# Writing out GpSimd's edge program and moving the zeroing of the grids

## What was changed

GpSimd's loop over turns becomes a program written out for the 160 tiles; row numbers are read from the whole-program tiles, and `rows_of` with its copies is gone. In each tile the scatter stands between the two gathers. The DMAs that zero the tables move, unchanged, from SyncE's part of the first normalisation to its part of the first layer's projection, ahead of the stores of the projected rows.

```diff
-def normalise(nc, m, src, dst, eps, ..., ahead=None, clear=False, onto=None):
+def normalise(nc, m, src, dst, eps, ..., ahead=None, onto=None):
...
-                if clear:
-                    for table in (m.grid, m.grid1, m.tokens):
-                        ...
-                            sp.dma_start(to, m.zeros[...]).then_inc(m.c["zeros_out"].sem, 16)
...
-    def run(self, columns, logs=None):
+    def clear_tables(self, sp):
+        m = self.m
+        for table in (m.grid, m.grid1, m.tokens):
+            table = table.rearrange("(p r) h -> p (r h)", p=P)
+            n = max(n for n in range(1, m.zeros.shape[1] + 1) if table.shape[1] % n == 0)
+            for k in range(0, table.shape[1], 8 * n):
+                to = table[:, k:min(k + 8 * n, table.shape[1])].rearrange("p (r n) -> p r n", n=n)
+                sp.dma_start(to, m.zeros[:, 0:n].unsqueeze(1).to_broadcast(list(to.shape))).then_inc(m.c["zeros_out"].sem, 16)
+                m.clearing += 1
+
+    def run(self, columns, logs=None, clear=False):
...
                 if not self.started:
                     self.start(sp)
+                if clear:
+                    self.clear_tables(sp)
...
-        SCATTER = 5
+        LAG = 5
...
-                def after(counter, n):
-                    pool.wait_ge(counter.sem, n)
-                    pool.sem_inc(waited.sem, 1)
-
-                def turn(i, parity, first=False, last=False):
-                    if not last:
-                        cols = bass.ds(i * U, U)
-                        nc.gpsimd.tensor_copy(rows_of[:, parity, 0], m.from_row[:, cols])
-                        ...
-                    for j in range(U):
-                        ...
+                def gather(n, to, table, row):
+                    j = n % U
+                    nc.gpsimd.indirect_dma_start(
+                        out=to[:, j], out_offset=None, in_=table,
+                        in_offset=bass.IndirectOffsetOnAxis(ap=row[:, n:n + 1], axis=0)).then_inc(landed[j].sem, 16)
+
+                def scatter(n):
+                    pool.wait_ge(scored.sem, scored.at(n + 1))
+                    if n:
+                        pool.wait_ge(scattered.sem, scattered.at(16 * n))
+                    nc.gpsimd.indirect_dma_start(
+                        out=grid, out_offset=bass.IndirectOffsetOnAxis(ap=m.cell[:, n:n + 1], axis=0),
+                        in_=score[:, n % U], in_offset=None).then_inc(scattered.sem, 16)
...
-                turn(0, 0, first=True)
-                with pool.Fori(0, TURNS // 2 - 1) as i:
-                    turn(2 * i + 1, 1)
-                    turn(2 * i + 2, 0)
-                turn(TURNS - 1, 1)
-                turn(TURNS, 0, last=True)
+                for n in range(ET + LAG):
+                    if n < ET:
+                        gather(n, source_rows, from_dram, m.from_row)
+                    if n >= LAG:
+                        scatter(n - LAG)
+                    if n < ET:
+                        gather(n, target_rows, to_dram, m.to_row)
...
-                normalise(nc, m, m.X, m.H, m.eps5, turned=m.HT, ahead=projection, clear=True)
+                normalise(nc, m, m.X, m.H, m.eps5, turned=m.HT, ahead=projection)
...
-                    projection.run(m.HT)
+                    projection.run(m.HT, clear=(layer == 0))
```

More of the change, by code:

```diff
@@ L264, in log_counts, with normalise @@
         logs.close()
-def normalise(nc, m, src, dst, eps, scale=None, shift=None, turned=None, ahead=None, clear=False, onto=None):
+def normalise(nc, m, src, dst, eps, scale=None, shift=None, turned=None, ahead=None, onto=None):
     with ExitStack() as ctx:
@@ L656, in edge_scores @@
         params = m.c["params"]
-        rows_of = sb("rows_of", [P, 2, 3, U], U32)
         source_rows = sb("source_rows", [P, U, W], F32)
@@ L673, in edge_scores @@
         scored, scattered = m.c["score_ready"], m.c["scattered"]
-        waited, copied = m.c["waited"], m.c["copied"]
         to_ready, from_ready, hots_used, counted, emptied = (
@@ L688, in _ @@
             def _(pool):
-                def after(counter, n):
-                    pool.wait_ge(counter.sem, n)
-                    pool.sem_inc(waited.sem, 1)
-                def turn(i, parity, first=False, last=False):
-                    if not last:
-                        cols = bass.ds(i * U, U)
-                        nc.gpsimd.tensor_copy(rows_of[:, parity, 0], m.from_row[:, cols])
-                        nc.gpsimd.tensor_copy(rows_of[:, parity, 1], m.to_row[:, cols])
-                        nc.gpsimd.tensor_copy(rows_of[:, parity, 2], m.cell[:, cols]).then_inc(copied.sem, 1)
-                        after(copied, copied.at(i + 1))
-                    for j in range(U):
[L704 to L716, removed]
@@ L850, in edge_scores @@
             c.close(32 * TURNS)
-        scored.close(ET), scattered.close(16 * ET), copied.close(TURNS), far.close(2 * C * ET)
+        scattered.close(16 * ET)
+        scored.close(ET), far.close(2 * C * ET)
         to_ready.close(C * ET), from_ready.close(C * ET), hots_used.close(C * ET), counted.close(C), emptied.close(len(saves))
```

## The program it belongs to

```python
def gatv2(x, src, dst, Ws, bs, Wd, bd, attn):
    H, D = attn.shape
    fs = (x @ Ws + bs).reshape(-1, H, D)
    fd = (x @ Wd + bd).reshape(-1, H, D)
    e = jax.nn.leaky_relu(fs[src] + fd[dst], 0.2)
    logits = jnp.einsum('ehd,hd->eh', e, attn)
    m = jax.ops.segment_max(logits, dst, num_segments=N)
    ex = jnp.exp(logits - m[dst])
    denom = jax.ops.segment_sum(ex, dst, num_segments=N)
    alpha = ex / denom[dst]
    out = jax.ops.segment_sum(alpha[:, :, None] * fs[src], dst, num_segments=N)
    return jax.nn.elu(out)
h = gatv2(x, src, dst, W1s, b1s, W1d, b1d, attn1).reshape(N, DIM)
h = layer_norm(h + x, ln1_w, ln1_b)
out = gatv2(h, src, dst, Wos, bos, Wod, bod, attno).reshape(N, DIM)
return layer_norm(out, lno_w, lno_b)
```

## Where the time went without the edit

| | before |
|---|---|
| median of 3 runs | 4295.67 us (4295.15 to 4302.76) |
| the profiled execution's own time | 4286.48 us |
| its span | 4284.8 us |
| first edge phase, GpSimd's first gather | at 189.00 us |
| busy: PE / DVE / ACT / POOL | 3106.5 / 1781.5 / 1276.6 / 1262.7 us |
| granted TensorE clock, mean | 0.849 |

### Profiler output for the unedited kernel

How to read it: one execution, slowest core, us unless ns; L and a number is a source line. 1 busy time by engine, 2 the same in 40 slices (tenths; PEclk the granted TensorE clock), 3 DMA queues, 4 the chain that set the end, 5 groups by cost and what they waited for, 6 DMA issues and landing times. The chain is left out here.

```text
span 4284.8 us, 46087 instructions
## 1 busy us (share of the span) xinstructions
PE 3106.5 (73%) x13923; PEld 1912.8 (45%) x13923; DVE 1781.5 (42%) x3617; ACT 1276.6 (30%) x2024; POOL 1262.7 (29%) x1270
## 2 busy tenths in 40 slices
PE   0855556536877878754587849789769997879995
PEld 0422223225444444432456425675445554556663
DVE  2377777748245555555447251651220002211111
ACT  0133333325166666641025010650204400000000
POOL 0177777720157777650115000420100000000001
PEclk7976776768989999887789969899879998979998
DMA  7366666643366666752521010110115401035632
GB/s 279 108 188 192 189 185 184 185 171 122 108 199 196 199 196 203 216 154 93 163 98 45 20 61 22 38 58 22 46 54 172 151 1 67 1 144 189 232 119 73
DMA packets 155377, 550.79 MB, mean 129 GB/s; under 512 B 44306, under 2 KB 46738, under 8 KB 149492
## 3 DMA queue, kind: packets, MB, share of 16 engines
q0 software_dynamic: 66864, 275.66, 22.1%
q1 hardware_dynamic: 88388, 273.44, 18.1%
HBM read 558.38 MB, written 61.41 MB: 145 GB/s over the span
## 5 line engine op out<-in xcount | busy, mean ns | idle before, releaser
L811 PE MATMUL psum<-from_hot,to_hot 128*128 128x512 bf16 x2400 | 848.1, 447 | 472.3 <-DVE from_hot L746 458.0
L811 PEld LDWEIGHTS psum<-from_hot,to_hot 128*128 128x128 bf16 x2400 | 266.2, 111 | 907.2 <-issue 556.9
L559 PE MATMUL psum<-weights,HT 128*128 128x384 f32 (+7 forms) x1800 | 567.8, 477 | 74.7 <-DVEq L583 59.4
L798 ACT ACTIVATE to_hot<-distance,ones 128x640 bf16<-128x640 f16 x480 | 397.3, 828 | 681.1 <-PE psum L813 673.6
L813 PE MATMUL psum<-from_hot,to_hot 128*128 128x128 bf16 x2400 | 587.3, 245 | 0.0
L740 DVE TENSOR_TENSOR summed<-source_rows,target_rows 128x776 f32<-128x776 f32 (+1 forms) x320 | 308.6, 964 | 494.6 <-DMA target_rows<-to_rows,rows_of 493.6
L559 PEld LDWEIGHTS psum<-weights,HT 128*128 128x128 f32 x1800 | 338.4, 202 | 302.6 <-issue 114.1
L795 ACT ACTIVATE distance<-iota,minus_to 128x640 f16<-128x640 f16 x480 | 390.0, 812 | 228.6 <-PEq L522 228.6
L714 POOL DMA_INDIRECT grid<-score,rows_of x320 | 341.3, 1067 | 234.4 <-DMA grid<-score,rows_of 124.6
L905 POOL TENSOR_SCALAR sum_t<-broad,scores 128x640 f32<-128x640 f32 x95 | 181.6, 1919 | 734.6 <-POOLq L1443 633.5
L706 POOL DMA_INDIRECT source_rows<-from_rows,rows_of x320 | 324.3, 1013 | 117.3 <-issue 76.8
(11 more groups left out here) (358 smaller groups left out, 3877.5 us busy)
## 6 DMA issues: line engine op xcount, KB each, us to landing
gate<-in_L_ffn_w_gate SPq DMA_DIRECT2D x18, 2304.0 KB, 9.0
up<-in_L_ffn_w_up SPq DMA_DIRECT2D x18, 2304.0 KB, 14.7
down<-in_L_ffn_w_down SPq DMA_DIRECT2D x18, 2304.0 KB, 19.7
wl<-in_L_ffn_Wl SPq DMA_DIRECT2D x16, 1536.0 KB, 6.9
weights<-in_L_gnn_W SPq DMA_DIRECT2D x8, 2304.0 KB
log_t<-log_counts SPq DMA_DIRECT2D x50, 320.0 KB, 3.2
weights_turned<-in_L_gnn_W_turned SPq DMA_DIRECT2D x36, 384.0 KB, 4.0
grid<-zeros SPq DMA_DIRECT2D x4, 3200.0 KB, 27.2
```

Of the source, the lines that this page charges most:

```text
L559: ins = nc.tensor.matmul(m.psum[:, 3 * (u % 2) + c, 0:hi - lo], columns[:, k, t * P:(t + 1) * P], weights[:, j % 2, k, lo:hi], start=(k == ...
L798: nc.scalar.activation(to_hot[:, j % HOTS], distance[:, j % 2], ACT.Relu, bias=m.ones[:, 0:1], scale=-1.0).then_inc(to_ready.sem, 1)
L811: nc.tensor.matmul(wide(t), rows, from_hot[:, slot, 0:512], start=first, stop=last)
```

## Measured

Faster: a run takes 1.1% less time than it did.

The kernel after took 4247.11 us (median of 4, 4242.69 to 4257.06), the kernel before 4295.41 us in the same comparison: ratio 0.9892, interval 0.9864 to 0.9919, or 48 us less. The profiled span went from 4284.8 to 4241.0 us.

What follows compares the result with a forecast made beforehand. SyncE's zeroing was taken to hold up the start and GpSimd to set the pace in both edge phases. 4295.7 - 43 (zeroing) - 30 (GpSimd's loop) gave about 4223 us, range 4182 to 4262.

Steps and rivals of the forecast that it cites:

- the zeroing: Start, SyncE's queue: moved behind the first normalisation, it lets VectorE's first projection instruction come at about 46 us, 43 us less.
- GpSimd's program: Both edge phases: writing out the loop saves 37 us of copies, counted as 30 because scatter waits are met more often.
- The copies: Edge phases, start of each eight-tile turn: three copies make the gap 1.23 us instead of 0.30; 40 turns lose 37 us.
- The order: Edge phases: the three transfers keep the same cycle, so the scatter's wait is not shortened by it; no time counted.
- The way to a slower kernel: Edge phases: instruction fetching beside busy DMA queues adds 0.12 us to each of 960 transfers, 115 us, 4338 us; slower 0.04.

## Looking back

### Why the prediction was right in direction and too large

The forecast was 4223 us, 73 us less, as the sum of 43 for the zeroing and 30 for GpSimd's program. The kernel came down by 48 us, to 4247.11 from 4295.41. Both terms came out right in total, the second with some luck; what failed is the step that gave the scatter's new place no price.

**The main cause.** All of the net gain is the zeroing. The written-out program gains 30 us, and the new order of the three transfers takes 25 of them back, because it puts GpSimd's gathers into the time of two VectorE instructions, the sum of the gathered rows and the weighing behind it (the leaky ReLU and the attention weights), which hold up GpSimd while they run. By runs of the parts: with the zeroing moved alone the kernel took 4252.0 us (-43.3); with the program written out as well, in the old order, 4222.4 (-29.6 more); with the scatter put between the gathers, which is the whole change, 4247.1 (+24.7).

**The zeroing: right.** The prediction read that VectorE, idle for 49.88 us ahead of the projection, waited for the block's end and that this end was SyncE's, busy issuing zeroing DMAs until 89.0 us. It put VectorE's next instruction at 46 us and the gain at 43. The instruction came at 44.28 us, the first gather 45.9 us earlier, and the zeroing alone gained 43.3 us. The zeroing beside the projection's products hurt nothing that shows: SyncE was through with it at 88.5 us, 10 us earlier than the 98 that the prediction allowed (44 us of issuing instead of 52), and began the stores of the first rows at once.

**The copies: right in total, with two errors that cancel.** The prediction counted 40 turns at 0.93 us each, 37 us, and took 7 off because a faster program would wait longer for its scatters. Written out in the old order the kernel gained 29.6 us by the medians. One profile of each shows what that is made of: the first edge phase (first gather to last scatter) fell from 708.9 to 683.7 us and the second from 754.9 to 750.4. The copies and the idle time behind them were worth 20 us in the first phase and 23 in the second, 43 and not 37. The idle time ahead of the scatters took back 2 and 9 us, 11 and not 7, as the prediction said it would. The rest is the transfers themselves: 7 us shorter in the first phase and 9 longer in the second, which was not foreseen.

**The order: wrong.** The prediction said that scatter, gather, gather is the same cycle in both kernels and so left the order out. The cycle is the same for GpSimd and for the scatter's wait, but the tile's two gathers are no longer neighbours: the target gather now comes behind the scatter, its rows land 4.1 us after its issue instead of 4.6 (medians over both phases), and in the first phase VectorE's sum starts 3.09 us after the target gather's end instead of 3.76. This moves VectorE against GpSimd by 0.67 us, and two of VectorE's instructions, the sum (0.97 us) and the weighing (0.95 us), each with two f32 inputs from SBUF, now start just ahead of gathers. A gather that starts 0.1 to 0.75 us into one of them ends 0.82 to 0.87 us after it, wherever it began, and so takes up to 1.76 us instead of 0.95. In the first phase this took 59 us of GpSimd's time, where the same program in the old order lost 14 and the kernel before 20, and 94 of 480 transfers took over 1.2 us against 18 and 32. The idle time ahead of the scatters took up a part of it, and the phase came out at 706.5 us, where the old order took 683.7.

Three measurements tie this to VectorE and not to the written-out program or to the DMA queues. The order alone, put into the old loop, cost 49 us (4301.2 against 4252.0 us with the zeroing moved alone), so it is not the program. With the weighing replaced by a reduction of one input and the same length, transfers that met it took 0.96 us on average instead of 1.35, while those that met the sum, which kept both inputs, still took up to 1.76. And with both replaced, the two orders took the same time, 4182.94 and 4183.15 us (one execution each; the four of the whole change lie within 14 us, and the order had cost 25), and the first phase of the new order was 10.6 us the shorter of the two. So the order showed no cost of its own.

The Trainium skill has this on its page "SBUF — State Buffer", section "Who interferes with whom": a VectorE instruction with two SBUF inputs contends with a GpSimd instruction that reads SBUF, because its second input comes through a read interface that both share under an exclusive lock, and `tensor_reduce` never contends on this chip. The traces agree: in the first phase of the kernel after, transfers with the reduction running 0.12 us after their start took 0.97 us on average and 1.00 at most (113 of them), those with the weighing running 1.35 and 1.76. The same section infers that `tensor_tensor` leaves the generation of descriptors alone; for these indirect transfers the measurement decides otherwise: with the sum running 0.12 us after their start they took 1.22 us on average and up to 1.76 (116 of them).

**The way to a slower kernel that the prediction named, a new cost of fetching the written-out program's instructions: did not come.** That program kept gaps of 0.30 us between transfers, and with the sum and the weighing replaced its gathers took 0.95 to 0.97 us on average. The 0.12 us that the prediction set on each transfer came from no row.

**In the second phase** the order cost little in the written-out program (753.2 against 750.4 us), as it mostly exchanged one hold for another: 31 us at the sum instead of 13, 14 at the weighing instead of 23.

**What stays open.** The stretch between the two edge phases took 255 to 269 us over the eight profiled executions, with no clear relation to the parts of the change. It moves single profiles by up to 13 us, so their spans differ by other amounts than the medians do: by 15.6 us and not 29.6 between the loop and the written-out program in the old order. Why a gather lands 0.6 us later directly behind another gather was not tried. The runs with one-input instructions leave out parts of the scores and have one time each. They show that the sum and the weighing hold GpSimd, but not by which property: the replacement takes away the second input and the wide result together. VectorE's one-hot rows, which read one tile and write 640 columns in 0.38 us, hold gathers as well: those that started inside one ended 0.82 to 0.83 us after it in the first phase of the kernel after, at most 1.10 us long. So not two inputs alone make an instruction hold. Which part of a gather is held, the reading of its row numbers or something else, no run tells.

### What to carry to other kernels

When instructions are put in another order on one engine, look at what the engine beside it is doing at the moment each one starts, not only at dependencies and queues: a shift of 0.7 us in a period of 4.4 cost nearly as much as the copies of 40 loop turns had. On GpSimd, compare an instruction's mean with its shortest rows; here a mean of 1.15 us over a floor of 0.95 was a second engine holding it up, and the row of VectorE that ended 0.83 us before the gather did named the instruction. Test a program's order and its unrolling apart, since one can hide the other's gain.

### What the runs showed of the hardware that was not expected

- An indirect DMA instruction of GpSimd seems to be held at one point only. In the first phase of the kernel after, one that starts up to 0.3 us before VectorE's sum, or in its last tenth of a microsecond, takes 0.95 to 0.97 us; one that starts 0.1 to 0.75 us into it ends 0.82 to 0.87 us after it. VectorE does not pay: 123 sums that started with such a transfer running took 0.97 us on average and 1.00 at most.
- VectorE's one-hot rows, with one tile as input and 640 columns written, hold these instructions just so: they end 0.82 to 0.83 us after the row, for the 22 that start well inside one in the same phase.
- A gather directly behind another gather landed 4.6 to 4.7 us after its issue, one behind a scatter 4.0 to 4.1, in both orders of the written-out program.
- GpSimd's own small copies are held too: with the loop kept, the copy of `cell` (128x8) took 180 ns on average in the old order and 601 in the new, where ten of 20 in the first phase started just behind the weighing's start and took 0.92 to 1.03 us.
- VectorE's sum and weighing held up GpSimd, in the written-out program with the new order, for 59 + 45 us in the two phases; replacing both with reductions of one input took 40 us off the first phase (706.5 to 666.3) and 21.5 off the second (753.2 to 731.7).
